# Reordering the items of an interaction network's steps: whole items at the end of layer 1, layer 0 of block 1 inside layer 2 of step 0

### What is the reference?

```python
e = jnp.stack([tbl_f[ids[:, f]] for f in range(32)], axis=1)      # (2048, 32, 16): 32 gathered embeddings
x0 = h = e
xs = []
for i in range(3):                                                 # W0 (128, 32*32), W1 and W2 (128, 32*64)
    z = (x0[:, :, None, :] * h[:, None, :, :]).reshape(B, F * G, E)
    y = relu(einsum('oc,bce->boe', Ws[i], z) + bs[i])
    x_keep, h = (y[:, :64], y[:, 64:]) if i != 2 else (y, y)
    xs.append(x_keep)
z = jnp.sum(jnp.concatenate(xs, axis=1), axis=2)                   # (2048, 256)
h = relu(concatenate([z, dense_ctx], axis=1) @ W_top1 + b_top1)    # 272 -> 512
h = relu(h @ W_top2 + b_top2)                                      # 512 -> 256
y = h @ W_top3                                                     # 256 -> 1
```

### What was edited?

The pattern of kinds changes: layer 1 of a steady step goes from PPDPPFDF to PPDPPDFF, layer 2 from FPPDPPDF to FPDPFPDF (one P item less, one F item more). Step 0 gets FFDPPDFF, and takes its layer-1 items in the order in which their rows land (0, 1, 4, 5, 2, 3, 6, 7). The extra tasks move: in steady steps ScalarE's squares go behind item 3, VectorE's cut of the squares behind item 6, both shift products and both row sums behind item 7 (the sum of y0 and y1 a step later), y1 behind item 13. In step 0 the squares, shift products and layer 0 of block 1 stand at items 8 to 11 and h0 at 13 and 14.

```diff
@@ -60,23 +60,34 @@
 
 
 ITEMS = [(1, p) for p in range(PAIRS)] + [(2, p) for p in range(PAIRS)]
+FIRST_ITEMS = [(1, p) for g in range(LOADS) for p in range(PAIRS) if p % MATES // (MATES // LOADS) == g] + ITEMS[PAIRS:]
 N_ITEMS = len(ITEMS)
 L1_END, L2_END = ITEMS.index((1, PAIRS - 1)), ITEMS.index((2, PAIRS - 1))
 
 
 
-KIND = ["PPDPPFDF" + "FPPDPPDF"] * STEPS
+KIND = ["FFDPPDFF" + "FPDPFPDF"] + ["PPDPPDFF" + "FPDPFPDF"] * (STEPS - 1)
 ALL = tuple(range(N_ITEMS))
 
 
+def item(b, it):
+
+    return FIRST_ITEMS[it] if b == 0 else ITEMS[it]
+
+
+def in_step(b, steady, first):
+
+    return steady if b else FIRST_AT[first]
+
+
 def of_kind(b, it, kinds):
 
     return 0 <= b < STEPS and KIND[b][it] in kinds
 
 
 
-WHOLE = tuple(it for it in ALL if any(of_kind(b, it, "F") for b in range(STEPS)))
-CUT = tuple(it for it in ALL if any(of_kind(b, it, "DP") for b in range(STEPS)))
+WHOLE = tuple(i for i in ITEMS if any(item(b, it) == i and of_kind(b, it, "F") for b in range(STEPS) for it in ALL))
+CUT = tuple(i for i in ITEMS if any(item(b, it) == i and of_kind(b, it, "DP") for b in range(STEPS) for it in ALL))
 
 WHOLE_RING = 4
 CUT_RING = 6
@@ -89,19 +100,22 @@
 PE_LOW_AFTER = {"D": 2, "P": 2}
 
 ACT_LAYER2 = 3
-ACT_SQ = 4
-ACT_X4 = 5
+ACT_SQ = 3
+ACT_X4 = 6
 ACT_LAYER1 = 7
 ACT_H0 = (12, 13)
-ACT_Y0 = 5
+ACT_Y0 = 6
 ACT_TURN = (-1, -1, 0, 1)
-ACT_Y1 = 10
-DVE_SQ = 5
-DVE_Z0 = (6, 7)
+ACT_FIRST_TURN = (-1, -1, -1, -1)
+ACT_Y1 = 13
+DVE_SQ = 6
+DVE_Z0 = (7, 7)
 DVE_SUM2 = 7
-DVE_SUM01 = 12
+DVE_SUM01 = 7
+DVE_LAST_SUM01 = 14
 SQ_AFTER = 2
 PE_LAYER0 = 7
+FIRST_AT = {"act_sq": 8, "dve_sq": 9, "act_x4": 9, "dve_z0": (10, 11), "pe_layer0": 11, "act_h0": (13, 14)}
 GATHER_AT = (4, 5, 5, 6, 7, 7, 8, 8)
 WARM = 8
 WARM_GAP = 4
...
@@ -509,7 +523,7 @@
                     for kind in "DP":
                         for made in lows_after(b, it, PE_LOW_AFTER[kind], kind):
                             low_passes(*made)
-                    if it == PE_LAYER0 and b + 1 < BLOCKS:
+                    if it == in_step(b, PE_LAYER0, "pe_layer0") and b + 1 < BLOCKS:
                         layer0(b + 1)
                     for m in PE_TOP1.get(it, ()) if b == STEPS - 1 else ():
                         top1_kept(m)
@@ -639,25 +653,27 @@
             act.activation(w_hi[:, w_parts[1], :, :], w_staged[:, w_parts[1], :, :], ACT.Copy).then_inc(w_hi_ready, 1)
             begin_layer0()
             for b in range(STEPS):
-                for q in range(ACT_TURN.count(-1)):
+                turn = ACT_TURN if b else ACT_FIRST_TURN
+                for q in range(turn.count(-1)):
                     turn_h0(b, q)
                 for it in ALL:
                     if of_kind(b, it, "DP"):
                         high_part(b, it)
-                    if it in ACT_TURN:
-                        turn_h0(b, ACT_TURN.index(it))
+                    if it in turn:
+                        turn_h0(b, turn.index(it))
                     if it == ACT_LAYER2 and b:
                         end_layer2(b - 1)
-                    if it == ACT_SQ and b + 1 < BLOCKS:
+                    if it == in_step(b, ACT_SQ, "act_sq") and b + 1 < BLOCKS:
                         take_squares(b + 1)
-                    if it == ACT_X4 and b + 1 < BLOCKS:
+                    if it == in_step(b, ACT_X4, "act_x4") and b + 1 < BLOCKS:
                         take_x4(b + 1)
                     if it == ACT_LAYER1:
                         end_layer1(b)
                     if it == ACT_Y1:
                         end_y1(b)
-                    if it in ACT_H0 and b + 1 < BLOCKS:
-                        end_h0(b + 1, ACT_H0.index(it))
+                    for half, at in enumerate(in_step(b, ACT_H0, "act_h0")):
+                        if it == at and b + 1 < BLOCKS:
+                            end_h0(b + 1, half)
                     if it == ACT_Y0:
                         end_y0(b)
             end_layer2(BLOCKS - 1)
@@ -701,7 +717,7 @@
                                          ALU.mult, ALU.subtract).then_inc(sq_cut, 1)
 
             def products(b, it):
-                layer, p = ITEMS[it]
+                layer, p = item(b, it)
                 if p == 0:
                     dve.wait_ge(h0_ready if layer == 1 else h1_ready, b + 1)
                 if p == MATES:
@@ -740,6 +756,11 @@
                 dve.tensor_reduce(dst[:, bass.ts(n, ROWS)], src.rearrange("p (b e) -> p b e", e=EMBED),
                                   AX.X, ALU.add).then_inc(done, 1)
 
+            def sum_y01(n):
+                dve.wait_ge(y0_ready, n + 1)
+                dve.wait_ge(y1_ready, n + 1)
+                lane_sum(cin01, n, y01[:, n % 2, :], y01_summed)
+
             def sum_y2(n):
                 dve.wait_ge(y2_ready, n + 1)
                 lane_sum(cin2, n, y2[:, :], y2_summed)
@@ -774,16 +795,17 @@
                     products(b, it)
                     for made in lows_after(b, it, DVE_LOW_AFTER, "D"):
                         low_part(*made)
-                    if it == DVE_SQ and b + 1 < BLOCKS:
+                    if it == in_step(b, DVE_SQ, "dve_sq") and b + 1 < BLOCKS:
                         cut_squares(b + 1)
-                    if it in DVE_Z0 and b + 1 < BLOCKS:
-                        shift_products(b + 1, DVE_Z0.index(it))
+                    for part, at in enumerate(in_step(b, DVE_Z0, "dve_z0")):
+                        if it == at and b + 1 < BLOCKS:
+                            shift_products(b + 1, part)
                     if it == DVE_SUM2 and b:
                         sum_y2(b - 1)
-                    if it == DVE_SUM01:
-                        dve.wait_ge(y0_ready, b + 1)
-                        dve.wait_ge(y1_ready, b + 1)
-                        lane_sum(cin01, b, y01[:, b % 2, :], y01_summed)
+                    if it == DVE_SUM01 and b:
+                        sum_y01(b - 1)
+                    if it == DVE_LAST_SUM01 and b == STEPS - 1:
+                        sum_y01(b)
             sum_y2(BLOCKS - 1)
...
```

More of the change, by code:

```diff
@@ L163, in build @@
         n_cut = len(CUT) * 2 * CROSS
-        n_cut1 = sum(ITEMS[it][0] == 1 for it in CUT)
+        n_cut1 = sum(layer == 1 for layer, _ in CUT)
         w_parts = (slice(0, n_cut1), slice(n_cut1, len(CUT)))
@@ L420, in high_passes @@
             def high_passes(b, it):
-                layer, p = ITEMS[it]
+                layer = item(b, it)[0]
                 acc = acc1 if layer == 1 else acc2
-                first, last = p == 0, last_pass(b, layer) == (0, it)
+                first, last = it % PAIRS == 0, last_pass(b, layer) == (0, it)
                 if first:
@@ L428, in high_passes @@
                     pe.wait_ge(z_ready, items_until(b, it))
-                    w, z = WHOLE.index(it), slot(b, it, "F", WHOLE_RING)
+                    w, z = WHOLE.index(item(b, it)), slot(b, it, "F", WHOLE_RING)
                     for m in range(2):
@@ L434, in high_passes @@
                     pe.wait_ge(hi_ready, items_until(b, it, "DP"))
-                    w, z = CUT.index(it), slot(b, it, "DP", HIGH_RING)
+                    w, z = CUT.index(item(b, it)), slot(b, it, "DP", HIGH_RING)
                     for m in range(2):
@@ L445, in low_passes @@
                 pe.wait_ge(lo_ready[kind], items_until(b, it, kind))
-                w, z = CUT.index(it), slot(b, it, kind, LOW_RING[kind])
+                w, z = CUT.index(item(b, it)), slot(b, it, kind, LOW_RING[kind])
                 for m in range(2):
@@ L819, in by_item @@
         w = {n: v.transpose(0, 3, 2, 4, 1).reshape(PAIRS, 2, P, CROSS) for n, v in w.items()}
-        pairs = [w[layer][p] for layer, p in (ITEMS[it] for it in kind)]
+        pairs = [w[layer][p] for layer, p in kind]
         return np.ascontiguousarray(np.array(pairs).transpose(2, 0, 1, 3))
```

### Where does the old version spend its time?

The page is one execution under the profiler, slowest core; times in us unless marked ns, Lnnn a source line. Parts: engine busy times, 40 slices in busy tenths (PEclk is TensorE's granted clock), DMA queues, the critical chain, the costliest instruction groups (busy, mean ns, idle before and its releaser), DMA issues.

```text
span 279.1 us, 2780 instructions; the slowest of 8 cores (275.7 to 279.1 us)
## 1 busy us (share of the span) xinstructions
PE 257.4 (92%) x862; PEld 158.3 (57%) x862; DVE 223.0 (80%) x210; ACT 198.1 (71%) x257; POOL 215.7 (77%) x133
## 2 busy tenths in 40 slices
PE   0899498999999999999999999999999999998996
PEld 0343264567546655666466655665567546754674
DVE  0435857998989988998899889988998899958900
ACT  2332954999399948996699849984998499919523
POOL 4875598699889988999899989998899149932900
PEclk9999889999999999999999999999999999999999
DMA  6939279559704960398019920891169720000000
GB/s 140 266 64 220 52 183 204 113 96 264 148 16 105 247 146 7 60 257 188 10 20 232 219 46 16 225 237 32 20 175 221 174 78 0 2 0 1 0 0 2
DMA packets 14113, 31.31 MB, mean 112 GB/s; under 512 B 3377, under 2 KB 9090, under 8 KB 12050
## 3 DMA queue, kind: packets, MB, share of 16 engines
q1 hardware_dynamic: 9266, 27.88, 43.8%
q10 hardware_dynamic: 2784, 2.72, 3.6%
q0 software_dynamic: 2048, 0.53, 2.0%
HBM read 30.36 MB, written 0.75 MB: 111 GB/s over the span
## 4 chain that ended last, share of the span: by engine, by line
DVE 32%; PE 26%; ACT 16%; issue 14%; DMA 6%; POOL 6%; SPq 0%; DVEq 0%
DVE z_cut L727 10%; ACT z_hi L603 8%; DVE psum L727 7%; PE psum L431 6%; PE psum L437 6%; PE psum L448 6%; POOL emb L355 6%; DVE z_lo_D L735 5%; PE psum L438 5%; DVE z L694 5%; DMA emb<-table,index_sb 3%; DVE cin L740 3%; ACT psum L524 2%; DVE zsq_cut L700 2%; DMA x<-x_rows 2%
## 5 line engine op out<-in xcount | busy, mean ns | idle before, releaser
L366 POOL TENSOR_TENSOR z_lo_P<-z_cut,z_hi 128x1024 fp32r<-128x1024 f32 x64 | 152.3, 2407 | 31.0 <-ACT z_hi L603 27.0
L437 PE MATMUL psum<-z_hi,w_hi 128*128 128x512 f32 x192 | 81.7, 425 | 10.9 <-ACT z_hi L603 9.2
L524 ACT ACTIVATE psum<-psum,bias_sb 32x512 f32<-32x512 f32 (+1 forms) x96 | 62.1, 647 | 40.5 <-issue 23.7
L727 DVE TENSOR_TENSOR z_cut<-xrep,psum 128x1024 f32<-128x1024 f32 x64 | 76.3, 1214 | 4.1 <-ACT psum L524 4.1
L438 PE MATMUL psum<-z_hi,w_lo 128*128 128x512 f32 x192 | 76.7, 400 | 0.0
L355 POOL DMA_INDIRECT emb<-table,index_sb x64 | 62.9, 983 | 15.9 <-issue 14.9
L603 ACT ACTIVATE z_hi<-z_cut 128x1024 fp32r<-128x1024 f32 x64 | 66.7, 1055 | 3.0 <-DVE z_cut L727 2.3
L431 PE MATMUL psum<-z_whole,w_full 128*128 128x512 f32 x128 | 60.2, 592 | 0.3 <-DVE z_whole L727 0.3
L437 PEld LDWEIGHTS psum<-z_hi,w_hi 128*128 128x128 f32 x192 | 36.4, 189 | 38.6 <-ACT z_hi L603 24.4
L727 DVE TENSOR_TENSOR z_whole<-xrep,psum 128x1024 f32<-128x1024 f32 x32 | 38.9, 1215 | 14.0 <-issue 8.0
L448 PE MATMUL psum<-z_lo_P,w_hi 128*128 128x512 f32 x128 | 46.4, 443 | 0.0
(11 more groups left out here) (55 smaller groups left out, 115.8 us busy)
## 6 DMA issues: line engine op xcount, KB each, us to landing
xrep<-x_rows SPq DMA_DIRECT2D x64, 256.0 KB
z<-x_rows SPq DMA_DIRECT2D x14, 512.0 KB, 7.3
x<-x_rows SPq DMA_DIRECT2D x7, 256.0 KB, 5.6
xrep<-w_cut ACTq DMA_DIRECT2D x2, 768.0 KB
emb<-table,index_sb POOLq DMA_INDIRECT x64
w_full<-w_whole ACTq DMA_DIRECT2D x1, 512.0 KB
x_rows<-emb SPq DMA_DIRECT2D x8, 64.0 KB, 1.6
wt_sb<-wt SPq DMA_DIRECT2D x2, 256.0 KB, 13.2
```

The costliest lines, as they stand in the source:

```text
L366: pool.tensor_tensor(z_lo["P"][:, slot(b, it, "P", LOW_RING["P"]), :, :], z_cut[:, slot(b, it, "P", CUT_RING), :, :], z_hi[:, slot(b, it, ...
L437: pe.matmul(acc, w_hi[:, w, m, :], z_hi[:, z, m, :], start=(first and m == 0), stop=False)
L524: return act.activation(out_, in_, ACT.Relu, bias=b)
L727: dve.tensor_tensor(z, xrep[:, b % 2, 2 * (p % MATES):2 * (p % MATES) + 2, :], h.unsqueeze(1).broadcast_to([P, 2, TOK]), ALU.mult).then_in ...
```

### How fast was the old version?

| what | before |
|---|---|
| median of 3 runs (lowest, highest) | 284.15 us (282.47, 285.22) |
| the profiled execution: its own time, span of its slowest core | 281.37 us, 279.1 us |
| granted TensorE clock of the 8 cores | 0.988 to 1.0 |
| busy of the span: PE, DVE, ACT, POOL | 92%, 80%, 71%, 77% |
| VectorE begins layer 2 (item 8) of steps 0, 1, 2 at | 48.4, 77.6, 106.8 us |
| VectorE idle before the squares' cut, steps 0 and 2 | 3.11, 0.94 us |
| ScalarE's two squares of one block | 0.62 + 0.60 us |
| GpSimd residual of one P item | 2.4 us |

### What did the forecast say?

The prediction took a loop through ScalarE's high part of item 4 and TensorE's last four items to bound the steady step. 284.15 + 2.5 (step 0) + 2 (steady steps) = 288.6, shaded to 287.8 us, range 280.5 to 291.0.

### Faster or slower?

The kernel now needs 3.1% more time.

The kernel became slower: 291.54 us (median of 5 runs) against 284.15 us, a ratio of 1.031 with a 95% interval of 1.022 to 1.041.

The account below looks back on a forecast made before the run.

Parts of the forecast that it names:

- Slower rather than faster: Whole kernel: slower by over 1% given chance 0.54, within 1% 0.24, faster by over 1% 0.22.
- The loop named: Steady step: layer 1's end on TensorE, h1, layer-2 products and residuals, item 4's high part, TensorE's last four items; 29.2 us.
- The prediction's sum: Steady step after the change: 1.35 + 20.6 + 7.6 = 29.5 us, the 7.6 being TensorE's last items and tail.
- The first term: Steady steps: the loop grows from 29.2 to 29.5 us, 0.3 slower per step, 2 us over six.
- its 20.6 us: Steady step: from the first layer-2 product to the end of item 4's high part on ScalarE, 19.8 before.
- The second term: Step 0: layer 2 starts about 45.5 us instead of 48.4, h0 comes later; step 1 begins 2 to 3 us later.
- shaded down: Final total: the summed 288.6 us was lowered to a forecast of 287.8 us.
- The strongest other way: Steady loop bound by TensorE's work, about 27.9 us; seven steps save 9 us less step 0's 2.5: 278 us; no separate chance.

Follow-up runs that it names:

- the best arrangement: Kernel after with y1 back behind item 10 and steady-step squares back behind item 4's high part: ratio 1.007 to the kernel before, 284.0 us against 283.0.

### Why was the prediction right in direction and too small in size?

The main cause of the slowdown is where the extra tasks were put, in two places of about equal weight. In every steady step, y1 and the squares were put in front of the high parts that TensorE waits for, which made the step 30.08 us instead of 29.21. In step 0, layer 0 of block 1 was taken from the layer boundary, where it filled TensorE, into layer 2, where h0 for step 1 depends on it; the stretch from step 0's layer 2 to that of step 1 grew from 29.2 to 35.8 us and more. With the steady steps changed alone the ratio was 1.014, with step 0 changed alone 1.013, with both 1.031.

**Slower rather than faster: right.** The prediction doubted that the two VectorE gaps per step that the change aimed at (0.94 us before the squares' cut, 1.25 us at the layer boundary) bound the step. The first did vanish, and the second grew to 2.55 us: the idle time moved to the boundary, since the end of layer 1 came no sooner. The Trainium skill, Perfetto Trace Analysis, section Optimization Strategy, tells to look for the gaps of the engine one optimizes for and then for the semaphore behind them. The trace agrees in that second half above all: behind VectorE's gap stood layer 1's sum, behind that TensorE's wait for item 4's high part (133.93 us), and behind that ScalarE's row of thirteen microseconds without a gap.

**The loop named: right for the kernel after, misread in the kernel before.** The prediction's loop ran from the first layer-2 product to item 4's high part, then over the rest of layer 1 on TensorE, then over h1. The trace after shows it, with the wait for item 4's high part in it: 21.2 + 7.5 + 1.35 = 30.1 us. In the kernel before, TensorE took item 4 without a wait, and its last wait in layer 1 was for the high part of item 6, whose product stood behind the squares' cut. These rows are from the slowest core of the kernel before:

```profile
97.93 0.60 ACT L541 ACTIVATE psum<-x 128x512 f32<-128x512 f32 x1
...
98.57 0.75 DVE L700 SCALAR_TENSOR_TENSOR zsq_cut<-psum,bias_sb,zsq_cut 128x512 fp32r<-128x512 f32 x1 [0.94 <-ACT psum L541]
...
99.23 1.22 DVE L727 TENSOR_TENSOR psum<-xrep,psum 128x1024 f32<-128x1024 f32 x1
...
100.48 1.03 ACT L603 ACTIVATE z_hi<-psum 128x1024 fp32r<-128x1024 f32 x1
...
101.56 0.19 PEld L437 LDWEIGHTS psum<-z_hi,w_hi 128*128 128x128 f32 x1 [0.50 <-ACT z_hi L603]
```

So the gap before the squares' cut did stand in front of a wait of TensorE's, of 0.50 us, and the change took that wait away. The prediction's sum has this gain without naming it: 7.6 us from the end of item 4's high part to the end of layer 1, where the kernel before had 8.1.

Moving y1 alone back behind item 10 took 0.71 us from every step (29.37 us); moving the squares behind item 4 as well took 0.48 more (28.89 us). These two moves thus cost 1.19 us a step, and what else changed in a steady step gained 0.32: the kernel would have gained there had y1 and the squares stayed where they were.

**The first term mis-sized: the loop's length.** The prediction had 0.3 us per step, from a high part of item 4 that ends 20.6 us after the first layer-2 product, 0.8 later than before; measured were 21.2 us, 1.4 later, and 0.87 per step. Item 13's high part began 8.0 us after the first layer-2 product, before 8.1: the 0.7 us that the prediction expected from the sum of y0 and y1 leaving layer 2 did not come, as the residual of a D item now stands ahead of item 13's product, which began 6.8 us after the first one, before 6.3. From there to the end of item 4's high part ScalarE took 13.2 us for sixteen operations, before 11.7 for thirteen. The three added ones, y1 and the squares, are 1.9 us of distance between starts, and the old row had only 0.46 us of idle time to take them up. The prediction does not say how its 20.6 us is added up, so which of its parts was short stays open. A high part counted at 0.95 us each time, the distance from one to the next, would give about 12.6 us for the sixteen operations; behind it the relu into PSUM or y1 starts 1.09 us later (120.70 to 121.79, 125.56 to 126.65 us), and what follows a D item's high part 1.05. Five full steady steps at 0.87, 0.64 in layer 1 of step 1 (18.95 us from its first product to the first of layer 2, 18.3 before) and 0.23 in the last step (29.11 us, 28.88 before) make 5.2 us where the prediction had 2.

**The second term mis-sized: step 0.** The order of work came as forecast: a shorter layer 1, then h0 much later. Averaged over the eight cores, layer 1 of step 0 took 3.0 us less (17.1 us, before 20.1; forecast 2.9), and from the first layer-2 product to the first product of step 1 it took 17.6 us, 6.7 more than before (forecast 16.7 us, 5.8 more). So the time from the first product of step 0 to that of step 1 grew from 31.0 to 34.7 us, 3.7 us. The prediction's own figures give 2.9, which it entered as 2.5. About 0.7 of the 3.7 is the clock, a term that the prediction left out: in the kernel after, TensorE is idle 2.7, 1.6 and 0.8 us around 43 to 52 us, and the granted clock then falls to 0.50, the 1.2 GHz level, for 6.8 us on core 0 (by the windows above: 2.8 of the four at 0.65, and the four at 0.50). The Trainium skill, TensorE: Matmul & The Clock Gate, Part 1, says that the gate lets fewer pulses through when the engine has been less busy; the trace agrees, and with useless matmuls in the gaps the clock stayed at 1.0. That took the stretch to 35.8 us on all cores, but no further, and the kernel came out no faster (ratio 1.037, without the matmuls 1.031, the intervals overlap). With layer 0 of block 1 put back behind item 7, and the landing order and kinds kept, the stretch took 30.1 us. On the core that the prediction was read from, the first layer-2 product was forecast at 45.5 us and came at 45.15. That it fits so well is partly luck: layer 1 itself began 0.65 us sooner there, and its length fell by 2.6 us, not 2.9.

**The sum.** From the first product to the last instruction, 3.7 + 5.2 us are lost and 0.3 gained from the last step's first layer-2 product on, 8.6 us or the 3.1% measured; the prediction had 2.5 + 2, and was shaded down from there by 0.8 without a row behind it. (The mean span of the two profiled executions grew by 9.3 us, as layer 1 began 0.7 us later in the second one; no run shows whether that belongs to the change.) The strongest other way, a loop bound by TensorE's work with steps of 27.9 us, did not come: in the best arrangement tried the step took 28.9 us, with a wait of 0.62 us left for item 5. No run has both repairs, y1 and the squares back in the steady steps and layer 0 back in step 0. An estimate from the figures above, 2.6 us kept in layer 1 of step 0 and 0.3 in each later step, puts such a kernel about 4 us below the kernel before.

**What a reader may take wrongly from the page after.** The chain that ended last runs through GpSimd for 46% of the span. Yet with GpSimd's work untouched the step went from 30.08 to 28.89 us by moving ScalarE's tasks, and GpSimd itself had waited 60.9 us for ScalarE. The chain passes through an engine wherever each of its operations follows the last closely; it doesn't say that shortening them would help. Not tried was to take only the two sums' move or only one item's kind back in the steady step, so how the 0.32 us of gain divides between them is open.

### What carries over to other kernels?

An extra task moved in front of work that another engine waits for costs its full length in every repetition once its own engine has no gap there (here y1, 0.7 us a step); lay out that engine's row from its last gap to the product that is waited for, by start-to-start distances of the same pair of operations, before moving anything into it. Work that fills a dependency boundary on the busiest engine may be worth more there than its length: taking layer 0 out of layer 1's end shortened layer 1 of step 0 by 0.4 us (17.5 to 17.1) and made the stretch behind it 5.8 us longer or more (30.1 to 35.8). When a first step differs between cores, read the gain from several cores, as distances from one event to another, not from the time at which one core reached a point.

### What did the runs show of the hardware that I had not expected?

Steady steps repeat to 0.03 us on all eight cores (30.07 to 30.10 after, 28.88 to 28.91 in the best arrangement), so a difference of 0.3 us per step can be read from one profile, where the times of the runs scatter by some microseconds. The lower clock cost far less than its duration suggests. On core 1 of the kernel after, the fp32 matmuls of the first layer-2 item took 3.65 us instead of 1.98:

```profile
46.42 3.65 PE L445 MATMUL psum<-z_whole,w_full 128*128 128x512 f32 x4 [2.66 <-DVE z_whole L743]
49.99 0.50 PE L451 MATMUL psum<-z_hi,w_hi 128*128 128x512 f32 x1
```

The stretch was still 35.8 us, as without any loss of clock, since the next item's high part was not ready sooner: its first matmul began 4.84 us after the first layer-2 product on this core and on core 0, where TensorE had stood idle for 1.58 us before it. What it cost went by where it fell: on core 1 the clock was back at 1.0 in the window from 50 us on, 4.9 us after the first layer-2 product, and nothing was lost; on core 0 it was low from about 6 to 13 us after that product, while TensorE went from the last cut item before layer 0 of block 1 (54.03 us) into that layer without a wait, and the stretch was 1.8 us longer.
